# The D term of a state-space scan: two ScalarE passes and transposes, or matmuls with a diagonal

**Profile.** The page is one execution under the profiler, slowest core; times in us unless marked ns, Lnnn a source line. Parts: engine busy times, 40 slices in busy tenths (PEclk is TensorE's granted clock), DMA queues, the critical chain, the costliest instruction groups (busy, mean ns, idle before and its releaser), DMA issues. The chain is left out here.

```text
span 4078.6 us, 43502 instructions
## 1 busy us (share of the span) xinstructions
PE 3514.3 (86%) x14538; PEld 2196.0 (54%) x14538; DVE 2697.6 (66%) x4084; ACT 1957.6 (48%) x3030; POOL 2288.8 (56%) x1269
## 2 busy tenths in 40 slices
PE   6999999962999987888888888888888867289998
PEld 3555555531666653555555555555555555156665
DVE  5555555368631128888889999988999996764111
ACT  3333333250221125777777777777777765122111
POOL 1111111100655516899999999999999991055553
PEclk8999999985999998789989999988999978699999
DMA  1000010061344440000000000000000005134443
GB/s 66 31 31 31 31 33 30 25 214 16 88 115 118 111 114 23 16 16 16 16 1 16 16 16 16 16 16 16 16 11 6 11 11 166 59 78 108 117 112 69
DMA packets 194127, 206.04 MB, mean 51 GB/s; under 512 B 34832, under 2 KB 180624, under 8 KB 193952
## 3 DMA queue, kind: packets, MB, share of 16 engines
q1 hardware_dynamic: 165280, 169.20, 13.1%
q0 software_dynamic: 28672, 34.63, 4.8%
HBM read 152.40 MB, written 51.38 MB: 50 GB/s over the span
## 5 line engine op out<-in xcount | busy, mean ns | idle before, releaser
L1471 POOL TENSOR_TENSOR b_hc<-b_du,b_b_all 128x1024 f32<-128x1024 f32 x512 | 1198.0, 2370 | 93.1 <-PE b_ps_y L1835 52.9
L1635 ACT ACTIVATE b_ps_a<-b_delta,b_a_log 128x512 f32<-128x512 f32 x1024 | 686.7, 689 | 273.1 <-DVE b_hc L2018 270.3
L2018 DVE TENSOR_TENSOR_SCAN b_hc<-b_ps_a,b_carry,b_hc 128x512 f32<-128x512 f32 x512 | 622.8, 1264 | 55.3 <-ACT b_ps_a L1635 50.7
L2018 DVE TENSOR_TENSOR_SCAN b_hc<-b_ps_a,b_hc 128x512 f32<-128x512 f32 x512 | 607.0, 1212 | 69.4 <-ACT b_ps_a L1635 63.7
L1835 PEld LDWEIGHTS b_ps_y<-b_ident,b_hc 128*128 128x128 f32 x4096 | 524.7, 151 | 166.9 <-issue 84.1
L1835 PE MATMUL b_ps_y<-b_ident,b_hc 128*128 128x128 f32 x4096 | 582.9, 289 | 17.7 <-POOL b_hc L1481 17.7
L2033 DVE TENSOR_TENSOR b_hc<-b_hc,b_ps_c 128x1024 f32<-128x1024 f32 x352 | 422.3, 1200 | 54.5 <-PE b_ps_c L1842 53.3
L1481 POOL TENSOR_TENSOR b_hc<-b_hc,b_c_some 128x1024 f32<-128x1024 f32 x160 | 379.1, 2369 | 70.1 <-DVE b_carry L2024 65.2
L231 POOL TENSOR_TENSOR a_sq<-a_hs 128x1024 f32<-128x1024 f32 x16 | 30.9, 1933 | 674.4 <-DVE a_hs L506 674.4
L370 PE MATMUL a_ring<-a_h,a_w_mlp 128*128 128x512 f32 x768 | 344.5, 597 | 5.7 <-DVE a_h L477 5.7
L846 ACT ACTIVATE f_hid<-f_ring,f_b 128x512 f32<-128x512 f32 x128 | 87.9, 687 | 349.5 <-PE f_ring L937 349.5
(11 more groups left out here) (443 smaller groups left out, 5829.4 us busy)
## 6 DMA issues: line engine op xcount, KB each, us to landing
f_w<-in_f_w SPq DMA_DIRECT2D x32, 1024.0 KB, 7.5
g_w<-in_f_w SPq DMA_DIRECT2D x32, 1024.0 KB, 7.5
b_xr<-x SPq DMA_DIRECT2D x17, 512.0 KB, 4.4
a_xt<-in_x SPq DMA_DIRECT2D x16, 512.0 KB, 3.3
a_xr<-in_x SPq DMA_DIRECT2D x16, 512.0 KB, 4.4
x<-a_yt SPq DMA_DIRECT2D x16, 512.0 KB, 3.2
f_xt<-x SPq DMA_DIRECT2D x16, 512.0 KB, 4.7
rows_tab<-f_xn SPq DMA_DIRECT2D x16, 512.0 KB, 3.2
```

Of the source, the lines that this page charges most:

```text
L1471: eng.tensor_tensor(hc[:, u % RING], du[:, Hu % 2, 2 * i:2 * i + 2], b_all[:, n].unsqueeze(1).broadcast_to([P, 2, CH]), ALU.mult).then_inc ...
L1635: eng.activation(ps_a[:, q % BANKS], delta[:, H % 2, 2 * i + j], ACT.Exp, scale=a_log[:, 2 * i + j, n:n + 1]).then_inc(a_ready, 1)
L2018: eng.tensor_tensor_scan(h, ps_a[:, (2 * m + j) % BANKS], h, first, ALU.mult, ALU.add).then_inc(scanned, 1)
```

**Timings so far.**

| what | value |
| --- | --- |
| time, median of 3 | 4067.97 us (4066.92 to 4076.14) |
| profiled execution, its time and span | 4080.38 us, 4078.6 us |
| D term on ScalarE (L1593) | 64 passes, median 708 ns, from 1545.5 to 3311.7 us |
| D term on TensorE (L1822) | 256 transposing matmuls, from 1562.6 to 3342.2 us |
| GpSimd in 2400 to 2800 us, products of L1471 | 115 of 2373 ns |
| ScalarE in 2400 to 2800 us | 296.32 us busy |
| waits of L2018's scans for ScalarE's decays, 2400 to 2800 us | 23.2 us in 10 waits, longest 3.9 us |
| waits of GpSimd's L1471 for TensorE's additions, same stretch | 13.7 us in 6 waits, longest 3.8 us |

**Task.**

```python
x_conv = silu(_causal_dw_conv(x_in, conv_w, conv_b))
x_dbl = x_conv @ W_x
dt, Bm, Cm = jnp.split(x_dbl, [DT_RANK, DT_RANK + N_STATE], axis=-1)
delta = jax.nn.softplus(dt @ W_dt + b_dt)
A = -jnp.exp(A_log)
# _selective_scan(x_conv, delta, A, Bm, Cm, D), for each token and channel:
#   h = exp(delta * A) * h + delta * Bm * u     (u = x_conv, 16 states)
#   y = sum over the states of h * C  +  u * D
...
return y * silu(res) @ W_out
```

**Patch.** The D term goes to TensorE entirely. In the setup VectorE makes four 128x128 diagonals of D; `start_sum` multiplies the 128x128 blocks of `xc` by them with ordinary matmuls, which turn and scale in one. The two ScalarE passes of each turn, their buffer and their semaphore go. The ScalarE write of a new `xc` also waits until the sum that reads the old one has begun.

```diff
-        xc_d = sb("xc_d", [P, 2, CH])
+        diag_d = sb("diag_d", [P, KI, P])
...
                 elif name == "convolve":
                     if k == 0:
                         after(eng, du_ready, 2 * (G - 1))
+                        after(eng, added, NS * (2 * (G - 2) + 1) + 1)
...
-            def times_d(turn):
-
-                G, i = divmod(turn, 2)
-                eng.wait_ge(xc_ready, G + 1)
-                if turn:
-                    eng.wait_ge(added, NS * (turn - 1) + 1)
-                for j in range(2):
-                    c = 2 * i + j
-                    ins = eng.activation(xc_d[:, j], xc[:, G % 2, c], ACT.Copy, scale=tab[:, 2, c:c + 1])
-                ins.then_inc(xc_d_ready, 1)
...
                 if m == 0:
-                    times_d(0)
                     norm_rows(1)
...
-                if H < NH and s == 9:
-                    times_d(2 * H + 1)
...
-                    if s == 22:
-                        times_d(2 * H + 2)
...
                 H, i = divmod(turn, 2)
                 after(eng, y_read, turn)
-                eng.wait_ge(xc_d_ready, turn + 1)
+                eng.wait_ge(xc_ready, H + 1)
+                if turn == 0:
+                    eng.wait_ge(setup, DIAGS)
                 for t in range(TB):
                     for j in range(2):
-                        eng.matmul(ps_y[:, t, j * P:j * P + P], xc_d[:, j, t * P:t * P + P], ident[:, :],
-                                   start=t % 2 == 0 and j == 0, stop=False, is_transpose=True, skip_group_check=True)
+                        c = 2 * i + j
+                        eng.matmul(ps_y[:, t, j * P:j * P + P], xc[:, H % 2, c, t * P:t * P + P], diag_d[:, c],
+                                   start=t % 2 == 0 and j == 0, stop=False, skip_group_check=True)
...
+            for c in range(KI):
+                eng.tensor_scalar(diag_d[:, c], ident[:, :], tab[:, 2, c:c + 1], None, ALU.mult)
             diagonals(3).then_inc(setup, 1)
```

More of the change, by code:

```diff
@@ L1365, in state_space_block @@
         tail_saved = sem("tail_saved")
-        xc_ready, gates_ready, xc_d_ready = sem("xc_ready"), sem("gates_ready"), sem("xc_d_ready")
+        xc_ready, gates_ready = sem("xc_ready"), sem("gates_ready")
         high_ready, dt_ready, mid_left, mid_ready, low_left = sem("high_ready"), sem("dt_ready"), sem("mid_left"), sem("mid_ready"), sem("low_left")
```

**Estimate beforehand.** The prediction took GpSimd, nearly full, as the bound. From 4068 us it took 8 us for the chain net of TensorE's dearer matmuls and 6 us for the clock, 14 in all: 4054 us, between 4031 and 4073.

**Outcome.** Run time went down by 1.2%.

The changed kernel takes 4024.11 us (median of 4, 4019.55 to 4025.22) against 4069.66 us for the kernel before in the same runs (median of 4, 4066.92 to 4076.14). The ratio is 0.9882, with a 95% interval from 0.987 to 0.9893: 45.6 us less. The profiled execution has a span of 4022.5 us, 56.1 us less than that of before; the kernel before varies by 9 us in these runs, and its profiled execution (4080.38 us) was slower than all four.

A forecast was written before the change was run, and what follows sets the result against it.

The forecast's parts named there:

- the bound: State-space loop: GpSimd nearly full, 374.75 us of 400; its 25 us idle is the most other engines' changes can win.
- the chain: Step 22: two ScalarE passes, 1.33 us, delay delta, additions, then GpSimd, once in each of 15 chunks; at most 20 us.
- the passes at step 9: Two ScalarE passes at step 9, where ScalarE has slack; nothing counted for removing them.
- a shorter idle gap may spare part of the low clock in some chunks; I count 6 us.: TensorE after its 2.09 us wait for the split copy: possible second gain from less low clock, 6 us.
- The cost on TensorE: Start of each sum: eight ordinary matmuls at 1.7 to 1.9 us against 1.04 for transposes, 0.8 us more a turn.
- The strongest rival: Chunk boundaries: longer sum starts hold TensorE, ScalarE's gain lost in waits; 26 us less 8, 4086 us; slower: chance 0.12.

**Why the prediction was wrong.**

The main cause of the 46 us gain is where two ScalarE passes stood, and what TensorE's clock did behind them. Before, the two passes D·u for the next chunk (1.33 us) came at step 22 of a chunk's 32 steps, between two of the copies by which ScalarE splits the rows of B and C into bf16 parts. TensorE waits for the second copy to take its part off; call that matmul the take-off. With nothing changed but these two passes moved eight steps later the kernel took 4009.16 us against 4071.47; with them alone put back into the changed kernel it took 4101.65 us against its 4024.11.

**Named rightly: the bound and the chain.** The prediction took GpSimd as nearly full, the passes at step 9 as free, and the two at step 22 as on the chain that delays delta, TensorE's additions of the states and then GpSimd. The runs bear out all three. GpSimd's busy time in 1640 to 3200 us rose by 50 us as its waits shrank by 45. The passes of step 9 put back alone into the changed kernel gave 4022.5 us against 4024.11. TensorE's wait for the copy fell from 2.09 to 0.64 us in the chunks shown, by 1.45 where 1.33 was said.

**The step that failed: "a shorter idle gap may spare part of the low clock in some chunks; I count 6 us."** This term was the main one. Before, the gap was followed by 10 us at a granted clock of 0.52, in which the matmul of delta took 2.07 us in place of 1.12 and a projection 3.78 in place of 1.98; after, those 10 us ran at 1.00. From the take-off to the second addition behind it was 10.17 us and is 5.76, so 4.4 us are saved beyond the 1.45 of the gap. The place of the two passes is worth 62 us by the kernel with them moved. Taking 1.33 us in each of 15 chunks as passed on in full (20 us, an upper bound), at least 42 us remain that go with the clock, seven times what was counted. The kernel with one of the two passes left in place and the other moved says the same in another way: half of the delay, and 4065.68 us, 91% of the loss. The prediction had GpSimd's wait of 3.47 us and the delta matmul at the lower clock in its rows, called the clock the cause of the wait, and then priced the clock at 0.4 us a chunk. That the shorter gap would go without a fall in all chunks could not be known from them; that the term was worth up to 3.5 us a chunk could, and the range had no room for it.

**The cost on TensorE was also mis-sized, the other way.** The prediction put eight ordinary matmuls of 128x128 at 1.7 to 1.9 us from a row of 1.89 us with x8, taken as eight matmuls. In the program that line has four matmuls for each such group: an ordinary float32 matmul stands as two records, a transpose as one. Measured, eight take 2.05 us at the upper clock and 3.30 to 3.53 us at a mean clock of 0.60 to 0.56, where eight transposes take 1.04 and, at 0.61, 1.67. The extra cost of a turn is 1.0 to 1.9 us, not 0.8. The ordinary matmuls alone cost 33 us in the kernel as it was (4104.85 against 4071.53), and 11 us where the passes are gone (4024.11 against 4012.8).

**The sum.** Predicted: 20 for the chain, less 12 for TensorE (netted at 0.5 us a chunk to 8), plus 6 for the clock: 14 us. Measured: 59 us for the passes with transposes kept (4071.53 to 4012.8), less 11 for the matmuls, which leaves 47. That it comes near the 45.6 us of the direct comparison is no second proof: both end at the same 4024.11 us and differ only in the runs of the kernel before beside them (4071.53 and 4069.66 us). The sign was right; the size was off by three times, and the time lies below the range.

**The strongest rival** was that the longer start of each sum would hold TensorE and end slower, at 4086 us. That cost exists, but the fall of the clock that was avoided outweighs it. It shows in the wait that is left. TensorE's clock in the changed kernel still falls around the silus of steps 17 to 19, about a wait of TensorE for ScalarE of 3.66 us, and the start of the sum can come in that stretch:

```profile
2404.00:2411.00 7.00, 5.25 (x12) 3.19 (x13) 4.49 (x4) 6.01 (x10) 5.20 (x3) 0.53 0.00 0
```

```profile
2405.75 3.78 PE L1770 MATMUL b_side<-b_w_in,b_u_cols 128*128 128x512 f32 x4 [3.66 <-ACT b_sres L1528]
...
2409.33 2.88 PE L1810 MATMUL b_ps_y<-b_diag_d,b_xc 128*128 128x128 f32 x16
...
2413.16 4.68 POOL L1471 TENSOR_TENSOR b_hc<-b_du,b_b_all 128x1024 f32<-128x1024 f32 x2 [3.96 <-PE b_ps_y L1823]
```

In that chunk the new matmuls take 2.88 us, and GpSimd waits 3.96 us for the additions behind them. With the transposes kept and the passes moved, its waits for additions in 1640 to 3200 us are 19.9 us, against 30.7 in the changed kernel and 50.1 before.

**The theory that the kind of matmul holds the clock.** The change itself makes it plausible: the clock of the loop rose from 0.91 to 0.96 when ordinary matmuls replaced transposes. But the ordinary matmuls alone left it at 0.91, and the passes moved alone brought it to 0.94. The step from 0.94 to 0.96 is all that can be theirs, and the kernel is slower with it. The Trainium skill, page TensorE: Matmul & The Clock Gate, Part 4, says that transpose-mode does not count as busy in the same way for the clock; the last step agrees in direction, but no run here isolates it, since TensorE is also busy for longer with the ordinary ones.

What stays open is the rule by which the clock falls. Before the take-off, gaps of 1.4 us and of 2.0 to 2.1 us were followed by the lower clock and gaps of 0.64 us were not, in all chunks but the first, but the kernels differ in the rest of their timing too. The length of the gap is not the whole of it. In the chunk of before whose gap of 2.09 us was followed by 10 us at 0.52, TensorE had just waited longer for a silu, and the clock from 2431 to 2449.8 us was 1.00 throughout:

```profile
2434.83 1.99 PE L1785 MATMUL b_side<-b_w_in,b_u_cols 128*128 128x512 f32 x4 [3.64 <-ACT b_sres L1527]
```

In the 20 us ahead of the take-off the clock falls in 5 of 13 chunks of before and in all 14 of after. So the changed kernel loses some of the clock there that the kernel before kept, and gains more behind the take-off. That the fall behind the take-off comes with the passes at step 22 and goes with them is shown; why a gap of this size suffices there is not.

**What to carry to other kernels.**

A short pass on an engine with slack can be dear by its place: look at who waits for the instruction behind it, and try to move it before replacing it by work on a fuller engine. Here the move alone gave 62 us and the change 46. Where a gap of TensorE is followed by instructions at double their usual duration, price a shorter gap by the whole slow stretch and not by its own length, and give the range room for both outcomes. Before taking a cost from a row with a count, check in the program how many matmuls stand behind the count.

**What the runs showed of the hardware.**

- An ordinary float32 matmul appears as two records and costs about twice the transpose of the same 128x128 block: 2.05 us against 1.04 for eight, each with new weights, at the upper clock.
- The lower clock followed idle gaps of TensorE of only 1.4 to 2.1 us inside otherwise dense work, in every chunk but the first. With it, a delay of 0.7 us a chunk cost 56.5 us over 15 chunks, 3.8 us each. A gap of 3.64 us in another place was followed by 15 us at the upper clock.
